# First pair's rotary work split between VectorE and GpSimd, second-half keys behind unit 0's scores

## The diff under test

In pair 0, VectorE rotates head A's query halves and writes their low parts; GpSimd does head B's, ahead of and behind its rotary weights of pair 1. Head A has counters of its own. The second half's keys become a job of pair 0's unit 0 slot, behind that unit's scores; the query jobs of the second half move one unit back, to units 1 and 2. The low parts of the second half's latents move on VectorE behind unit 0's mask. B's rounding of the second half moves from unit 5 to unit 6.

```diff
-PRE = {..., "cq1_0": 3, "cq1_1": 1, "kb": 5}
+PRE = {..., "cq1_0": 3, "cq1_1": 1}
-        names += {0: ["A_1"], 1: ["B_1"], 3: ["v_0", "v_1"]}.get(u, [])
+        names += {0: ["kb"], 1: ["A_1"], 2: ["B_1"], 3: ["v_0", "v_1"]}.get(u, [])
...
 # TensorE
-                if g == 0 and u < 2:
-                    query(0, 1, u, 0)
+                if g == 0 and u == 0:
+                    key(1, 0)
+                if g == 0 and u in (1, 2):
+                    query(0, 1, u - 1, 0)
...
             latent(1)
-            key(1, None)
...
 # ScalarE
-                if g == 0 and u < 2:
-                    copy_query(0, 1, u, 0)
-                if g == 0 and u == 1:
+                if g == 0 and u == 0:
+                    copy_key(1)
                     rotary_weights(1)
+                if g == 0 and u in (1, 2):
+                    copy_query(0, 1, u - 1, 0)
...
-                if g == 0 and u in (4, 5):
-                    round_query(0, 1, u - 4)
+                if g == 0 and u in (4, 6):
+                    round_query(0, 1, u // 6)
...
             round_latent(1)
-            copy_key(1)
...
 # GpSimd
                 if g == 0:
+                    rope(0, 0, 1)
+                    rest_of_query(0, 0, 1)
                     rotary_weights(1)
+                    rope(0, 1, 1)
+                    rest_of_query(0, 1, 1)
...
 # VectorE
-                if u in (3, 4) and g == 0:
-                    first_rope(1, u - 3)
-                if u in (5, 6) and g == 0:
-                    first_rest(1, u - 5)
+                if u == 0 and g == 0:
+                    rest_of_latent(1, 0)
+                    rest_of_latent(1, 1)
+                if u == 3 and g == 0:
+                    first_rope(1)
+                if u == 5 and g == 0:
+                    first_rest(1)
...
-            first_rope(0, 0)
-            first_rope(0, 1)
-            first_rest(0, 0)
+            first_rope(0)
             dve.tensor_copy(maskrow[:, S - P:], job(None, "mask")[:, 0:P]).then_inc(dve_freed, 1)
-            first_rest(0, 1)
-            rest_of_latent(1, 0)
-            rest_of_latent(1, 1)
+            first_rest(0)
```

More of the change, by code:

```diff
@@ L70 @@
 ATT_BANK = 7
-PRE = {"cq0_0": 0, "cq0_1": 1, "m": 4, "ka": 5, "a_0": 6, "b_0": 7, "mask": 4, "cq1_0": 3, "cq1_1": 1, "kb": 5}
+PRE = {"cq0_0": 0, "cq0_1": 1, "m": 4, "ka": 5, "a_0": 6, "b_0": 7, "mask": 4, "cq1_0": 3, "cq1_1": 1}
 LAST_OUT = (0, 1, 2, 3, 7, 4, 0, 1)
@@ L356, in build @@
         rope_set = sem("rope_set")
+        first_roped = sem("first_roped")
+        first_lo_set = sem("first_lo_set")
         q_hi_set = sem("q_hi_set")
@@ L423, in turn_rope, with roped, rest_taken @@
             queue.dma_start(dst[b, :], src[a, :]).then_inc(signal, 16)
+        def roped(n, c, h):
+            return 3 * (4 * n + 2 * c + h) - 3 if n else 3 * c + 3
+        def rest_taken(n, c, h):
+            return 4 * n + 2 * c + h - 1 if n else c + 1
         @block.sync
@@ L511, in _ @@
                 if g == PAIRS - 1:
-                    sp.wait_ge(rope_set, 12 * PAIRS)
+                    sp.wait_ge(rope_set, roped(PAIRS - 1, 1, 1))
                     sp.dma_start(base_w, ffn_w[:, 0:KD * D].rearrange("p (k n) -> p k n", k=KD)).then_inc(ld_ffn, 16)
@@ L573, in score @@
                     pe.wait_ge(q_hi_set, 4 * g + 2 * (u // 8) + h + 1)
-                    pe.wait_ge(q_lo_set, 4 * g + 2 * (u // 8) + h + 1)
+                    if g == 0 and h == 0:
+                        pe.wait_ge(first_lo_set, u // 8 + 1)
+                    else:
+                        pe.wait_ge(q_lo_set, rest_taken(g, u // 8, h))
                 if g == 0 and u % 8 == 0:
@@ L853, in copy_query @@
             def copy_query(n, c, h, g):
-                k = 4 * n + 2 * c + h
                 o = job(g, query_job(n, c, h))
-                if n >= 1:
-                    act.wait_ge(q_lo_set, k - 3)
+                if n == 1 and h == 0:
+                    act.wait_ge(first_lo_set, c + 1)
+                elif n >= 1:
+                    act.wait_ge(q_lo_set, rest_taken(n - 1, c, h))
                 act.activation(raw[:, c, h, :], o, ACT.Copy).then_inc(raw_set, 1)
@@ L864, in round_query @@
             def round_query(n, c, h):
-                k = 4 * n + 2 * c + h
-                act.wait_ge(rope_set, 3 * k + 3)
+                if n == 0 and h == 0:
+                    act.wait_ge(first_roped, 3 * c + 3)
+                else:
+                    act.wait_ge(rope_set, roped(n, c, h))
                 act.activation(q_hi[:, h, half(c)], raw[:, c, h, :], ACT.Copy).then_inc(q_hi_set, 1)
             def copy_key(c):
-                o = job(None, f"k{'ab'[c]}")
+                o = job(None if c == 0 else 0, f"k{'ab'[c]}")
                 act.activation(key_raw_sb[:, half(c)], o, ACT.Copy).then_inc(key_raw, 1)
@@ L1056, in rotary_weights @@
                 if n >= 2:
-                    pool.wait_ge(rope_set, 12 * n)
+                    pool.wait_ge(rope_set, roped(n - 1, 1, 1))
                 pool.wait_ge(st_rot_hi, 2 * n + 1)
@@ L1068, in rope @@
             def rope(n, c, h):
-                k = 4 * n + 2 * c + h
                 rows, cols = rot_rows(h), half(c)
[L1072 to L1075, removed]
+                if n >= 1 and h == 1:
+                    pool.wait_ge(rope_set, roped(n, c, 0))
+                elif n >= 1:
+                    pool.wait_ge(q_lo_set, rest_taken(n, 0, 1) if c else rest_taken(n - 1, 1, 1))
                     if n >= 2:
@@ L1083, in rope @@
                                    ).then_inc(rope_set, 1)
-                pool.wait_ge(rope_set, 3 * k + 2)
+                pool.wait_ge(rope_set, roped(n, c, h) - 1)
                 pool.tensor_tensor(raw[rows, c, h, :], raw[rows, c, h, :], swp[rows, c, :], ALU.add).then_inc(rope_set, 1)
@@ L1089, in rest_of_query @@
                 if h == 0:
-                    pool.wait_ge(rope_set, 3 * (4 * n + 2 * c) + 6)
+                    pool.wait_ge(rope_set, roped(n, c, 1))
                 cols = half(c)
@@ L1188, in rest_of_key, with first_rope, first_rest @@
                                   ).then_inc(key_lo_set, 1)
[L1190 to L1203, removed]
+            def first_rope(c):
+                rows, cols = rot_rows(0), half(c)
+                dve.wait_ge(q_turned[c][0], 2 * UNF)
+                dve.tensor_tensor(swp[rows, c, :], swp[rows, c, :], cos_sin[rows, 1, cols], ALU.mult).then_inc(first_roped, 1)
+                dve.tensor_tensor(raw[rows, c, 0, :], raw[rows, c, 0, :], cos_sin[rows, 0, cols], ALU.mult
+                                  ).then_inc(first_roped, 1)
+                dve.wait_ge(first_roped, 3 * c + 2)
+                dve.tensor_tensor(raw[rows, c, 0, :], raw[rows, c, 0, :], swp[rows, c, :], ALU.add).then_inc(first_roped, 1)
+            def first_rest(c):
+                dve.wait_ge(q_hi_set, 2 * c + 1)
+                dve.tensor_tensor(q_lo[:, 0, half(c)], raw[:, c, 0, :], q_hi[:, 0, half(c)].bitcast(F32), ALU.subtract
+                                  ).then_inc(first_lo_set, 1)
             def mask_unit(g, u):
```

## What the kernel has to compute

```python
c_q = hidden_states @ w_q_down
q_nope, q_rope = c_q @ w_q_up_nope, c_q @ w_q_up_rope          # 32 heads
c_kv, k_rope = hidden_states @ w_kv_down, hidden_states @ w_k_rope
q_rope, k_rope = _apply_rope(q_rope, ...), _apply_rope(k_rope, ...)
q_lat = einsum('bhsd,hdr->bhsr', q_nope, wuk)
scores = einsum('bhsr,btr->bhst', q_lat, c_kv) + einsum('bhsd,btd->bhst', q_rope, k_rope)
probs = softmax(where(causal, scores / sqrt(192), min))
out_lat = einsum('bhst,btr->bhsr', probs, c_kv)                # then w_uv, w_out
x = _layernorm(x + attention);  x = _layernorm(x + ffn(x))
```

## Where the time went without the edit

| | us |
|---|---|
| median of 3 runs | 685.87 |
| the profiled execution's own time | 686.05 |
| its span | 684.2 |
| PE busy | 650.9 (95%) |
| DVE busy | 546.6 (80%) |
| POOL busy | 436.2 (64%) |
| PE busy in 34.6 to 68 us (33.4 us) | 25.88 |
| PE busy in 68 to 150 us (82 us) | 80.25 |

### Its profile

One profiled execution on the slowest core, in us unless ns is written; L12 is line 12 of the kernel. 1 busy time (PEld: TensorE's weight loads), 2 busy tenths in 40 slices (PEclk: granted clock), 3 DMA queues, 4 the chain that ended last, 5 costly groups with the idle time before them and its releaser, 6 DMA issues.

```text
span 684.2 us, 11062 instructions
## 1 busy us (share of the span) xinstructions
PE 650.9 (95%) x3215; PEld 443.6 (65%) x3215; DVE 546.6 (80%) x1209; ACT 468.4 (68%) x1008; POOL 436.2 (64%) x390
## 2 busy tenths in 40 slices
PE   7977999999999999999999999999999999978995
PEld 3565666676767676767666676666666766544874
DVE  1598788888888888888888888888888888858665
ACT  2368777685858586868677777868595858555524
POOL 1007959686777868595959595868777686403551
PEclk9999999999999999999999999999999999999999
DMA  8466748375655657484837483747566554851003
GB/s 305 128 182 157 181 105 193 113 181 154 164 170 141 193 133 192 117 207 109 210 98 206 108 195 107 190 136 181 152 153 182 139 156 122 236 131 33 1 1 123
DMA packets 91514, 102.37 MB, mean 150 GB/s; under 512 B 13888, under 2 KB 74688, under 8 KB 91200
## 3 DMA queue, kind: packets, MB, share of 16 engines
q1 hardware_dynamic: 85696, 93.81, 52.1%
q10 hardware_dynamic: 5760, 7.87, 3.9%
HBM read 35.83 MB, written 2.23 MB: 56 GB/s over the span
## 4 chain that ended last, share of the span: by engine, by line
PE 65%; POOL 10%; DMA 6%; ACT 6%; issue 5%; DVE 5%; SPq 3%; ACTq 0%; POOLq 0%; DVEq 0%
PE bank_ps L606 15%; PE bank_ps L583 9%; PE bank_ps L585 7%; PE bank_ps L587 7%; DMA swp<-raw 4%; POOL raw L1085 3%; POOL swp L1081 3%; POOL raw L1082 3%; PE bank_ps L629 3%; PE bank_ps L630 3%; PE bank_ps L631 3%; PE bank_ps L723 2%; SPq L451 2%; PE bank_ps L564 2%; ACT far_sb L912 1%
## 5 line engine op out<-in xcount | busy, mean ns | idle before, releaser
L1209 DVE CUSTOM_DVE_ANT_0 bank_ps<-bank_ps,maskrow 128x128 f32<-128x128 f32 (+7 forms) x256 | 194.9, 762 | 79.0 <-PE bank_ps L587 77.6
L912 ACT ACTIVATE far_sb<-bank_ps,low_col 128x1024 f32<-128x1024 f32 (+3 forms) x128 | 121.7, 951 | 89.9 <-DVE low_col L1209 89.9
L606 PE MATMUL bank_ps<-turned,values 128*64 128x512 f32 (+3 forms) x768 | 142.8, 501 | 2.0 <-ACT turned L928 2.0
L583 PE MATMUL bank_ps<-key_hi,q_hi 128*128 128x512 f32 (+5 forms) x384 | 123.5, 376 | 10.2 <-ACT far_sb L912 5.7
L1227 DVE STREAM_TRANSPOSE far_sb<-far_sb 128x1024 f32<-128x1024 f32 (+3 forms) x124 | 127.8, 1040 | 0.5
L583 PEld LDWEIGHTS bank_ps<-key_hi,q_hi 128*128 128x128 f32 x384 | 66.4, 189 | 80.3 <-issue 53.2
L1081 POOL TENSOR_TENSOR swp<-swp,cos_sin 64x512 f32<-64x512 f32 x60 | 77.1, 1285 | 60.8 <-DMA swp<-raw 55.8
L585 PE MATMUL bank_ps<-key_lo,q_hi 128*128 128x512 f32 (+5 forms) x384 | 111.1, 343 | 0.0
L587 PE MATMUL bank_ps<-key_hi,q_lo 128*128 128x512 f32 (+5 forms) x384 | 110.8, 343 | 0.0
L1092 POOL TENSOR_TENSOR q_lo<-raw,q_hi 128x512 fp32r<-128x512 f32 x60 | 76.5, 1286 | 47.1 <-ACT q_hi L867 45.7
L606 PEld LDWEIGHTS bank_ps<-turned,values 128*64 128x64 f32 x768 | 48.6, 137 | 68.6 <-issue 61.8
(11 more groups left out here) (166 smaller groups left out, 1103.8 us busy)
## 6 DMA issues: line engine op xcount, KB each, us to landing
turned<-far_sb SPq DMA_DIRECT2D x192, 128.0 KB, 2.9
turned<-far_sb SPq DMA_DIRECT2D x180, 96.0 KB, 2.2
turned<-far_first SPq DMA_DIRECT2D x192, 56.0 KB, 2.3
qw_sb<-in_qw SPq DMA_DIRECT2D x16, 576.0 KB, 4.3
ow_sb<-in_ow SPq DMA_DIRECT2D x16, 576.0 KB, 6.2
att<-inv_rows SPq DMA_DIRECT2D x64, 128.0 KB, 3.2
swp<-raw ACTq DMA_DIRECT2D x120, 64.0 KB, 2.6
y<-in_x SPq DMA_DIRECT2D x1, 2048.0 KB, 12.2
```

Of the source, the lines that this page charges most:

```text
L583: pe.matmul(o, q_hi[:, h, qs], key_hi[:, h, keys], start=True, stop=False)
L606: mm = pe.matmul(bank_ps[R * h:R * h + R, ATT_BANK, s:], values[:, j, :], turned_keys(c, h, j), start=(j == 0), stop=(j == 4 * c + 3))
L912: act.activation(o, scores, ACT.Exp, scale=-1.0, bias=low_col[:, u:u + 1], accum_out=sum_col[:, u // 8, column(u):column(u) + 1]).then_inc ...
L1209: dve.tensor_tensor_reduce(out=o, in0=o, in1=maskrow[:, S - width(u):], scale=-SCALE, scalar=BIG, op0=ALU.add, op1=ALU.min, accum_out=low_ ...
```

## Expected

The prediction took pair 0's handover to bound the time, TensorE being busy nearly throughout from 68 us and passing a shift on. Only unit 5's shift counted: 685.87 - 0.7 = 685.2 us, range 683.2 to 687.2.

## Timing with the edit

Change in run time: +0.98%.

The kernel became slower: 692.94 us median of 6 runs (691.82 to 693.60) against 685.55 us before (684.36 to 686.84, also 6 runs beside it), ratio 1.0098 with a 95% interval of 1.0086 to 1.0110. The profiled execution took 692.85 us, its span is 691.0 us (before: 686.05 and 684.2).

What follows compares the result with a forecast made beforehand.

Steps and rivals of the forecast that it cites:

- 0.8 and then 0.7: Pair 0, unit 5: its mask some 0.8 us before 44.21, then its shift of some 0.7 us towards the handover.
- the shift: Unit 5 in pair 0: some 0.7 us earlier, passed on by TensorE from 68 us on.
- the handover: End of pair 0: when it hands over decides the time, as TensorE is busy nearly throughout from 68 us.
- unit 5's shift: Pair 0, unit 5: some 0.7 us earlier, the part of the saving that reaches the handover.
- the 0.7 us: Unit 5's shift in pair 0, expected to reach the handover and come off the 685.87 us.
- the prediction's 0.999: Whole kernel: the forecast time of 685.2 us against 685.87 us before, inside 0.3%.
- the rival: Pair 0: later second keys and mutual slowing eat the spared rotation; some 2 us more, 688 us; chance of slower 0.15.

Runs made afterwards that it cites:

- the split alone: Against the kernel before, GpSimd takes head B's rotations of pair 0, the second half's keys stay ahead of unit 0's scores: 688.36 us, ratio 1.0044.
- the order alone: Against the kernel before, only the second half's keys go behind unit 0's scores, with the jobs that move along; VectorE rotates both heads: 689.75 us, ratio 1.0045.

## Review

### Why the prediction was wrong

The main cause of the slower kernel: GpSimd's and VectorE's rotations in pair 0 run side by side, both read their operands from SBUF, and each holds the other up. VectorE's operations took 1.64 to 1.77 us in place of 0.69. With GpSimd's rotations replaced by fills that only write, as long in all, and with the order, the waits and the counters kept, the kernel took 686.31 us in place of 692.94: 6.6 of the 7.4 us.

- Predicted: without head B's rotation VectorE has head A's low part ready near 28.7 us and unit 0's scores begin some 1.6 us earlier than 30.46. This is the step that failed: it let VectorE keep its pace of 0.69 us an operation beside GpSimd. Counted from VectorE's first key rotation, so that earlier or later loads drop out, the scores began 8.72 us in before (30.46 - 21.74). In the change it was 9.90 us (31.15 - 21.25), because three operations took 5.03 us in place of 2.07. With GpSimd's reads gone it was 6.94 us (27.62 - 20.68), 1.8 us earlier than before: the saving was sized rightly, and the slowed engine ate it up.
- Predicted: the second keys end near 32.9 us. They ended near 36.9. They began 2 us late, and TensorE had idled 4.04 us ahead of them, so they ran mostly at the lower clock level and took 5.35 us; with a gap of 1.09 us, and in the kernel where the keys alone were moved and VectorE rotated both heads, with one of 2.31 us, they took 3.65. The slowed VectorE and the new order make this together: with head B's rotation on GpSimd and the keys left in front, TensorE waited only 0.62 us there, and that kernel took 688.36 us. To the mark (the time from VectorE's first key rotation to GpSimd's first rotation for pair 1's second half, 44.85 us before) the split alone added 3.7 us and the order alone 1.9 us, 5.6 together, against 7.3 us for both; by the ratios it is 0.44 and 0.45% against 0.98%, and the intervals leave open whether both simply add up. That the keys' 1.70 us more at the low clock make the difference is not shown: the kernel before had as much low clock in pair 0, only later.
- Predicted: unit 3's mask and low parts come 0.5 us later, unit 4's mask 1 us. They came 4.2 us (42.08 against 37.90) and 7.2 us later (48.91 against 41.70). With GpSimd's reads gone, and counted from the first key rotation, both came within 0.05 us of their old times (16.19 against 16.16 us, 19.99 against 19.96).
- Predicted: ahead of unit 5's mask VectorE is spared 2.05 us of head B's second rotation. It was spared them, and head A's three operations took 5.08 us in place of 2.05, so the saving was spent one and a half times over. (The prediction's own 2.05 us and 1 us make 1.05 us; it went on with 0.8 and then 0.7.) With the reads of GpSimd's second rotation alone taken away the kernel took 690.83 us, with those of its first alone 687.82; by the ratios to the kernel before, 2.5 and 4.8 us came back.
- Predicted: from unit 5 on, the turn of pair 1's queries beside the load of y and then GpSimd's chain carry the shift to the handover, and the steady state passes it on. The path held: GpSimd's first rotation for pair 1 waited for the turn and started 6.6 us later (58.94 against 52.31), and from GpSimd's first rotation for pair 1's second half to the end both kernels took 617.6 us. That unit 5's shift is what reaches the handover did not hold: counted from the first key rotation, unit 5's mask was 5.8 us later than before, ScalarE's issue of the turn 6.6 and GpSimd's rotation 7.1 us. Unit 4's and 5's masks came one behind the other, so that ScalarE began unit 4's exponential only at 49.62 us, when unit 5's mask (49.50) was under way, and the turn itself took 6.85 us in place of 6.31. With GpSimd's reads gone unit 5's mask came 0.45 us earlier than before, yet GpSimd's rotation 1.35 us later, so in its trace the 0.7 us do not arrive either. Its time cannot decide that: it is 1.0001 of the time before, and the interval (0.9983 to 1.0018) holds the prediction's 0.999 too.
- Named as the rival: the two engines slow each other, some 2 us more than before. That the engines slow each other was right and its size was wrong; it measured 6.6 us. The trace of the kernel before had a sign of it, the one spot in pair 0 where both engines had two-input operations at once: there VectorE's key rotation took 0.94 and 0.83 us in place of 0.69, and GpSimd's two weight operations 0.74 and 0.72 us in place of the 0.45 that the same operations took alone at 11.54 us. Timeline of the kernel before:

```profile
11.54 0.45 POOL L1059 TENSOR_TENSOR st_lo<-qw_sb,st_hi 128x128 fp32r<-128x128 f32 x1 [9.39 <-ACT st_hi L845]
...
35.82 0.74 POOL L1059 TENSOR_TENSOR st_lo<-qw_sb,st_hi 128x128 fp32r<-128x128 f32 x1 [23.23 <-ACT st_hi L845]
...
36.16 0.94 DVE L1181 TENSOR_TENSOR y<-y,cos_sin 64x512 f32<-64x512 f32 x1
...
36.71 0.72 POOL L1064 TENSOR_TENSOR st<-qw_sb,st 64x128 fp32r<-64x128 f32 x1
...
37.14 0.83 DVE L1183 TENSOR_TENSOR y<-y 64x512 f32<-64x512 f32 x1
```

On the cause, the Trainium skill (SBUF — State Buffer, "Who interferes with whom") says that a VectorE instruction with two SBUF inputs contends with a GpSimd instruction that reads SBUF, and not with one that only writes it. The trace agrees: 0.69 us beside fills, 1.64 to 1.77 beside rotations. The same page says that the loser waits for the whole instruction. The trace agrees with that too: in the change the two engines' operations end in turns, 0.55 and 1.1 us apart.

Left open: why executions of the kernel with the keys alone moved lie anywhere from 685.9 to 690.9 us. Alone, that order costs some 3 us by the ratio; with the split and without GpSimd's reads nothing of it is left in the time. That the spared rotation of head B pays for it there is likely, not shown.

### What to carry to other kernels

Moving elementwise work from VectorE to an idle GpSimd freed nothing here while both ran operations on operands in SBUF (on VectorE, two of them) side by side; count the pair as one engine for those, and move only work that falls where VectorE is idle or takes one of its inputs from PSUM. Look in the trace of the kernel before for a spot where both already overlap, and compare durations there with those of the same operation alone. Work that stands in front of a wait of TensorE may be the filler that hides a late operand: here, with VectorE slowed, moving it behind turned a 0.6 us wait into 4 us, and it ran mostly at the low clock as well. Before a loss is put down to the low clock, look where the kernel before had its low stretches.

### What was not expected of the hardware

- The blocking is mutual. GpSimd's 64x512 rotation operations took 1.59 to 1.73 us beside VectorE's against 1.26 to 1.29 alone, VectorE's 1.64 to 1.77 against 0.69: the shorter operation lost most.
- VectorE keeps its pace beside GpSimd where one of its inputs is in PSUM: the additions into `y` from a PSUM bank, 128x512, average 667 ns over 128 in the change, while GpSimd is busy about three quarters of the steady state (31.24 of 41 us from 109 to 150 us). In that stretch VectorE has no operation with two SBUF inputs, which fits that the steady state shows no sign of the blocking.
- The clock: behind a gap of 4.04 us the eight key matmuls took 5.35 us at a mean granted clock of about 0.6; behind gaps of 1.09 and 2.31 us they took 3.65 us at 1.00. The length of the gap alone does not tell: in the kernel before, behind a gap of 2.13 us, matmuls on 512 columns took 0.63 us in place of 0.40, and the mean clock of 40 to 46 us was 0.72.
